# Adding neighbouring scan states by accumulating DMA before TensorE sums them

### Which function is being tuned?

```python
def step(h, inp):
    d_t, B_t, C_t, x_t = inp
    dA = jnp.exp(d_t[..., None] * A)
    h = dA * h + (d_t * x_t)[..., None] * B_t[:, None, :]
    y = jnp.einsum('ben,bn->be', h, C_t)      # sum over the 16 states
    return (h, y)
...
y = ys.transpose(1, 0, 2) + D_skip * xi
y = y * jax.nn.silu(z)
return y @ out_proj_w
```

### What does the change do?

After every second state (n = 1, 3, ..., 13), GpSimd starts a DMA that adds the product of the state before it to the newer one in SBUF, both halves at once (128 partitions of 1024 float32). TensorE adds that sum four units after the unit of GpSimd's multiply, where it used to add each state two units after. States 14 and 15 are still added singly. Two tables of units are new; the combining of experts, the second feed-forward product and the convolution are cut into pieces that lie in neighbouring units, without leaving out work.

```diff
+PAIRS = (NS // 4, NS // 4 - 1)
...
 MISC = {
-    "F_T": 0, "F_P": 1, "F_H0": 2, "C_out": 3, "F_H1": 4, "F_H2": 5, "F_H3": 6, "C_T": 7, "C_router": 8,
-    "C_rank": 10, "F_Q": 11, "A_T": 13, "A_xi0": 14, "A_xi1": 15, "A_z0": 16, "A_z1": 17, "F_out": 19, "A_dt": 21, "A_BC": 22,
-    "A_dd0": 23, "A_dd1": 24,
+    "F_T": 0, "F_P": 1, "F_H0": 2, "C_out": 3, "F_H1": 4, "F_H2": 5, "F_H3": 7, "C_T": 6, "C_router": 8, "C_rank": 9, "F_Q": 11, "A_T": 13, "A_xi0": 15, "A_xi1": 17, "A_z0": 18, "A_z1": 19, "F_out": 23, "A_dt": 21, "A_BC": 22, "A_dd0": 24, "A_dd1": 25,
 }
+COMBINE = (27, 29, 29, 29)
 WHEN = {
-    "C_last": 0, "C_gate": 2, "B_init": 3, "C_squares": 5, "C_norm": 6, "C_route": 9, "C_choose": 10, "C_expo": 10, "C_slots": 11,
-    "C_weigh": 12, "C_scatter": 12,
-    "E_gather": 22, "E_combine": 28,
-    "F_act": 9, "F_norm": 21,
-    "A_load": 7, "A_squares": 10, "A_norm": 11, "A_silu": 18, "A_one": 19, "A_gate": 20,
-    "A_split": 24, "A_soft": 25, "A_delta": 27, "A_dx": 27, "C_store": 28, "C_rows": 29,
+    "C_last": 0, "C_gate": 2, "B_init": 3, "C_squares": 3, "C_norm": 5, "C_route": 9, "C_choose": 10, "C_expo": 14, "C_slots": 11, "C_weigh": 14, "C_scatter": 12, "E_gather": 20, "E_stats": 29, "F_act": 9, "F_norm": 24, "A_load": 7, "A_squares": 7, "A_norm": 12, "A_silu": 25, "A_one": 21, "A_gate": 21, "A_split": 24, "A_soft": 27, "A_delta": 29, "A_dx": 29, "C_store": 28, "C_rows": 29,
 }
...
                                        op=ALU.mult).then_inc(hc_ready, 1)
+                if n % 2 == 1 and n < NS - 1:
+                    pool.wait_ge(hc_ready, s.count("B", NS * NH, (n + 1) * NH))
+                    pool.dma_start(out=hc[:, total % NC_BUF, :, :], in_=hc[:, (total - 1) % NC_BUF, :, :],
+                                   accum_op=ALU.add).then_inc(paired[n // 2 % 2], 16)
...
             def add_state(s, k, half):
-                if k % 2 == 0:
-                    return
-                if s.has("B") and k > 1:
-                    stage, n = "B", k // 2 - 1
-                elif s.has("C") and k == WHEN["C_last"] + 1:
-                    stage, n = "C", NS - 1
+                if s.has("B") and k % 4 == 3 and k > 3:
+                    stage, n = "B", k // 2 - 2
+                    pe.wait_ge(paired[n // 2 % 2], 16 * (PAIRS[n // 2 % 2] * s.chunk("B") + n // 4 + 1))
+                elif s.has("C") and k in (0, WHEN["C_last"] + 1):
+                    stage, n = "C", NS - 2 + (k > 0)
+                    pe.wait_ge(hc_ready, s.count(stage, NS * NH, n * NH + half + 1))
                 else:
                     return
-                pe.wait_ge(hc_ready, s.count(stage, NS * NH, n * NH + half + 1))
                 add = pe.matmul(state_bank[half][:, :], ident[:, :], hc[:, s.count(stage, NS, n) % NC_BUF, half, :],
                                 start=False, stop=(n == NS - 1))
                 if half == NH - 1:
-                    add.then_inc(added, 1)
+                    add.then_inc(added, 1 if stage == "C" else 2)
...
-                            if k == MISC[name]:
+                            if k == MISC[name] - 1:
                                 bank_free(name, s)
                                 pe.wait_ge(halo_ready, s.count("A", 1, 1))
-                                for tap in range(NTAP):
+                                for tap in range(2):
+                                    pe.matmul(misc[:, :], w_taps[:, tap, half * P:(half + 1) * P],
+                                              shifted_columns[:, tap:tap + T], start=(tap == 0), stop=False)
+                            if k == MISC[name]:
+                                for tap in range(2, NTAP):
```

More of the change, by code:

```diff
@@ L286, in build @@
             sem("carried"), sem("added"))
+        paired = [sem(f"paired{b}") for b in range(2)]
         y_ready, ss2_ready, ms2_ready, rstd2_ready, hn_ready, acc_init = (
@@ L520, in iteration @@
                                 bass.IndirectOffsetOnAxis(ap=slot[q][:, c, j:j + 1], axis=0)).then_inc(gathered, 16)
-                    if s.has("E") and k == WHEN["E_combine"] + 1:
+                    if s.has("E") and k == WHEN["E_stats"] + 1:
                         pool.wait_ge(mv_ready, s.count("E", NJ, NJ))
@@ L912, in iteration @@
                                           stop=True).then_inc(misc_filled, 1)
-                        if k == MISC["F_Q"]:
+                        if k == MISC["F_Q"] - 1:
                             bank_free("F_Q", s)
                             pe.wait_ge(h_act, s.count("F", 1, 1))
-                            for f in range(NQ):
-                                last = pe.matmul(misc[0:RANK, :], w_u2[:, f, :], h_ffn[:, f, :], start=(f == 0),
+                            for f in range(2):
+                                pe.matmul(misc[0:RANK, :], w_u2[:, f, :], h_ffn[:, f, :], start=(f == 0), stop=False)
+                        if k == MISC["F_Q"]:
+                            for f in range(2, NQ):
+                                last = pe.matmul(misc[0:RANK, :], w_u2[:, f, :], h_ffn[:, f, :], start=False,
                                                  stop=(f == NQ - 1))
@@ L931, in iteration @@
                         for half, name in enumerate(("A_xi0", "A_xi1")):
-                            if k == MISC[name]:
+                            if k == MISC[name] - 1:
                                 bank_free(name, s)
                                 pe.wait_ge(halo_ready, s.count("A", 1, 1))
-                                for tap in range(NTAP):
+                                for tap in range(2):
[3 more added lines that the diff above has]
+                                for tap in range(2, NTAP):
                                     last = pe.matmul(misc[:, :], w_taps[:, tap, half * P:(half + 1) * P],
-                                                     shifted_columns[:, tap:tap + T], start=(tap == 0),
+                                                     shifted_columns[:, tap:tap + T], start=False,
                                                      stop=(tap == NTAP - 1))
@@ L1036, in tile_hidden, with combine @@
                                       op=ALU.mult).then_inc(hid_ready, 1)
-            def combine(s):
+            def combine(s, part):
                 q = s.parity("E")
[L1041 to L1046, removed]
+                if part == 0:
+                    dve.wait_ge(gathered, s.count("E", 16 * TOPK * NJ, 16 * TOPK * NJ))
+                    dve.wait_ge(acc_init, s.count("E", 1, 1))
+                c, first = divmod(2 * part, NJ)
+                if c > 0:
+                    dve.wait_ge(combined, s.count("E", TOPK * NJ, 2 * part - NJ + 2))
+                for j in (first, first + 1):
+                    if True:
                         dve.scalar_tensor_tensor(out=acc[q][:, j, :], in0=y_sel[:, c, j, :], scalar=weight[q][:, c, j:j + 1],
@@ L1171, in stage_a @@
                 q = s.parity("A")
-                if k == WHEN["A_silu"]:
-                    for half in range(NH):
+                for half in range(NH):
+                    if k == TAKE[f"A_xi{half}"] + 1:
                         dve.wait_ge(conv_ready, s.count("A", NH, half + 1))
@@ L1218, in iteration @@
                         q = s.parity("E")
-                        if k == WHEN["E_combine"]:
-                            combine(s)
+                        for part in range(4):
+                            if k == COMBINE[part]:
+                                combine(s, part)
+                        if k == WHEN["E_stats"]:
                             dve.wait_ge(combined, s.count("E", TOPK * NJ, TOPK * NJ))
                             layer_norm_stats(acc[q], stats, stats_ready)
-                        if k == WHEN["E_combine"] + 1:
+                        if k == WHEN["E_stats"] + 1:
                             layer_norm_aggregate(stats, mv, mv_ready)
```

### Where does the old version spend its time?

How to read it: one execution, slowest core, us unless ns; L and a number is a source line. 1 busy time by engine, 2 the same in 40 slices (tenths; PEclk the granted TensorE clock), 3 DMA queues, 4 the chain that set the end, 5 groups by cost and what they waited for, 6 DMA issues and landing times. The chain is left out here.

```text
span 1165.5 us, 14857 instructions
## 1 busy us (share of the span) xinstructions
PE 933.5 (80%) x4488; PEld 581.5 (50%) x4488; DVE 828.9 (71%) x1257; ACT 526.8 (45%) x1159; POOL 598.4 (51%) x593
## 2 busy tenths in 40 slices
PE   3458567888988898898979897989889979778715
PEld 1123233565556555664655555656555557566601
DVE  2198888888798778977887878877897994333210
ACT  1534634634563645454555555465636333423301
POOL 1166557546674468537664657455854772331051
PEclk9679888999998999899989899999999999898956
DMA  4110113446444545443454435445444554465400
GB/s 120 37 64 37 55 45 134 144 163 224 147 149 147 172 146 184 146 168 124 157 177 156 158 134 192 152 139 176 161 163 163 185 186 127 144 210 167 131 27 10
DMA packets 81537, 160.73 MB, mean 138 GB/s; under 512 B 12337, under 2 KB 55442, under 8 KB 81458
## 3 DMA queue, kind: packets, MB, share of 16 engines
q1 hardware_dynamic: 77362, 151.38, 39.5%
q0 software_dynamic: 4096, 8.40, 2.3%
HBM read 143.35 MB, written 16.38 MB: 137 GB/s over the span
## 5 line engine op out<-in xcount | busy, mean ns | idle before, releaser
L563 POOL TENSOR_TENSOR hc<-h,c_rows 128x512 f32<-128x512 f32 x256 | 326.3, 1286 | 215.5 <-DVE h L1015 174.9
L1015 DVE TENSOR_TENSOR_SCAN h<-decay,carry,bank 128x512 f32<-128x512 f32 x256 | 327.6, 1280 | 26.0 <-issue 0.9
L842 PE MATMUL bank<-hc,ident 128*128 128x512 f32 x512 | 275.1, 640 | 0.0
L1007 DVE TENSOR_TENSOR bank<-dx,bank 128x512 f32<-128x512 f32 x256 | 176.9, 691 | 18.5 <-PE bank L779 10.1
L798 PEld LDWEIGHTS bank<-xsT,w_tile 128*128 128x128 f32 x960 | 128.8, 205 | 93.7 <-issue 84.1
L1024 DVE SCALAR_TENSOR_TENSOR th_gate<-th_gate,bank 128x512 f32<-128x512 f32 x120 | 81.4, 678 | 131.4 <-ACT th_gate L625 131.0
L798 PE MATMUL bank<-xsT,w_tile 128*128 128x128 f32 x960 | 143.2, 296 | 34.5 <-DVE th_gate L1024 21.0
L593 ACT ACTIVATE decay<-delta,a_neg 128x512 f32<-128x512 f32 x256 | 169.4, 713 | 0.1
L809 PE MATMUL bank<-xsT,w_tile 128*128 128x128 f32 x960 | 134.2, 286 | 0.0
L602 ACT ACTIVATE xsT<-bank,w_rms 128x128 f32<-128x128 f32 x120 | 44.0, 367 | 196.5 <-PE bank L789 196.5
L820 PE MATMUL bank<-w_tile,hid 128*128 128x128 f32 x960 | 129.7, 279 | 1.7 <-DVE hid L1035 1.7
(11 more groups left out here) (156 smaller groups left out, 1009.4 us busy)
## 6 DMA issues: line engine op xcount, KB each, us to landing
w_tile<-in_L_attn_experts SPq DMA_DIRECT2D x120, 768.0 KB, 4.4
c_rows<-c_dram SPq DMA_DIRECT2D x64, 512.0 KB
xs<-xs_dram SPq DMA_DIRECT2D x120, 64.0 KB, 3.9
ys_dram<-ys SPq DMA_DIRECT2D x120, 64.0 KB, 4.2
x_in<-in_L_attn_hidden_states SPq DMA_DIRECT2D x8, 256.0 KB, 3.0
out<-y_out SPq DMA_DIRECT2D x8, 256.0 KB, 2.4
xs_dram<-h SPq DMA_DIRECT2D x2, 960.0 KB, 6.4
xs_dram<-hn,slot POOLq DMA_INDIRECT x64
```

What stands on the lines that cost most here:

```text
L563: pool.tensor_tensor(out=hc[:, total % NC_BUF, half, :], in0=h[:, total % NHB, half, :], in1=c_rows[:, m % 2, n % 2 * T:(n % 2 + 1) * T], ...
L842: add = pe.matmul(state_bank[half][:, :], ident[:, :], hc[:, s.count(stage, NS, n) % NC_BUF, half, :], start=False, stop=(n == NS - 1))
L1007: dve.tensor_tensor(out=u_bank[:, :], in0=dx[q][:, half, :], in1=b_bank[:, :], op=ALU.mult).then_inc(u_ready, 1)
L1015: dve.tensor_tensor_scan(out=h[:, s.count("B", NS, n) % NHB, half, :], data0=decay[:, n % ND, half, :], data1=u_bank[:, :], initial=carry[ ...
```

### How fast was the old version?

| | before |
|---|---|
| time, median of 3 (range) | 1164.81 us (1163.7 to 1167.47) |
| time of the profiled execution | 1167.21 us |
| its span | 1165.5 us |
| TensorE matmul, busy | 933.5 us, 80% |
| VectorE, busy | 828.9 us, 71% |
| GpSimd, busy | 598.4 us, 51% |
| ScalarE, busy | 526.8 us, 45% |
| DMA, mean rate | 138 GB/s |

### What did the forecast say?

TensorE was taken to bound the kernel; 120 us of additions saved, two thirds counted, 80 us off, with nothing for new units or DMAs, gave 1085 us, between 1040 and 1140 us, chance 0.85 for faster.

### Faster or slower?

Change in run time: -0.5%.

The changed kernel takes 1163.84 us at the median of 20 executions (1148.05 to 1171.59), the kernel before 1166.43 us on the same footing. The ratio is 0.995, with a 95% interval of 0.9928 to 0.9972. The ratio leaves out the seven longest of the changed kernel's 20 executions as slow ones, although their clock, 0.863 to 0.869, is within that of the rest, 0.860 to 0.878. By the ratio about 6 us were gained, and by the medians of all 20 about 3 us, where 80 were forecast.

What follows compares the result with a forecast made beforehand.

Steps and rivals of the forecast that it cites:

- 80 were forecast: Whole kernel: the us expected to be gained, about two thirds of 120 us of TensorE busy time saved.
- TensorE bounds the kernel where the change acts: Middle of the run: TensorE busy 91 and 90 of each 100 us, VectorE 79 and 82, so TensorE is the limit.
- About two thirds of the 120 us: State additions on TensorE: 7 of every 16 go, 120 us of busy time, of which 80 us reach the time.
- TensorE at 78 busy us in 100: TensorE after the change: about 78 in 100, below VectorE, so the two take turns as the limit.
- The price of the DMAs: 56 accumulating DMAs of 512 KB: issue 55 us against 215.5 us of GpSimd idle time; DMA engine load up roughly a fifth.
- The landing should be hidden: Pair DMAs: landing takes 4.4 us, perhaps twice that; the pair is added about 14 us after its second multiply is due.
- The strongest way to the other side: Slow or queued DMAs: TensorE waits 4 us at each of 56 pairs, 224 us, giving about 1269 us; slower had chance 0.11.
- I give them nothing by themselves: Moved units and split stages: they shift work without removing any, so they were counted as no gain.

### Why was the prediction wrong?

The main cause: the accumulating DMAs cost more than the additions that they spare. With the DMAs left out and the additions spared all the same, the changed kernel ran at 0.9685 of the time before, with them at 0.995; that is 31 us for the DMAs. With every state added singly in the new units it ran at 0.9832, so sparing the additions is worth only 17 us. The new units and pieces, by themselves, gained 20 us, and without them the pairs made the kernel 16 us slower (1182.89 us, ratio 1.0136). The three differences add up to the -6 us by construction, -20 - 17 + 31, since each is taken from the one before; what bears them out is that the pairs with their DMAs cost 16 us in the old units and 31 - 17 = 14 us in the new ones.

**"TensorE bounds the kernel where the change acts": it did not alone.** The prediction read this from a busy share of 90 in 100. Taking 88.6 us of multiplies from VectorE, and nothing from TensorE, made the kernel before 42 us faster (ratio 0.964). How much that kernel would gain from a cut on TensorE alone stays open. What the waits suggest, and no run isolates, is a round: an expert tile and a state go through TensorE, ScalarE and VectorE in a fixed order of units with one or two buffers each, and a unit that is long on one engine makes the others wait. VectorE's largest wait, for ScalarE's tanh behind TensorE's gate matmul, was 131.0 us before and 131.4 us after.

**"About two thirds of the 120 us": the term was mis-sized.** Of 120 us of additions on TensorE, 80 us were to reach the time. The busy time of the additions did fall, by 112.3 us, close to the 120 forecast. But with 108.9 us of additions spared and no DMAs, only about 17 us reached the time, less than a sixth. The prediction expected TensorE at 78 busy us in 100; it stood at 83 and 86. The other matmuls grew by 57.1 us as the granted clock fell from 0.911 to 0.867 on the mean, and the idle time by 48.6 us. The trace of the changed kernel shows the link: after TensorE had stood idle for 3.20 us before the ranking matmul, the granted clock was 0.50, the lower of its two levels (1.2 GHz in place of 2.4), for the next 5 us, and a group of eight tile matmuls took 1.91 to 2.06 us in place of 1.06. First TensorE's timeline, then the busy time by stretch (TensorE, weight loads, VectorE, ScalarE, GpSimd, granted clock, DMA share and GB/s):

```profile
512.47 1.06 PE L809 MATMUL bank<-xsT,w_tile 128*128 128x128 f32 x8
...
520.27 0.18 PE L887 MATMUL bank<-mask,earlier 128*128 128x32 bf16 x1 [3.20 <-DVE mask L1088]
...
520.49 2.06 PE L798 MATMUL bank<-xsT,w_tile 128*128 128x128 f32 x8
522.33 1.91 PE L809 MATMUL bank<-xsT,w_tile 128*128 128x128 f32 x8
```

```profile
511.00:516.00 5.00, 3.79 (x29) 2.93 (x27) 1.00 (x1) 2.74 (x12) 1.68 (x2) 1.00 1.06 246
...
521.00:526.00 5.00, 5.00 (x25) 4.68 (x23) 4.74 (x9) 1.84 (x4) 2.68 (x3) 0.50 0.00 0
```

The Trainium skill says in "TensorE: Matmul & The Clock Gate", in Part 1 on the clock gate, that the throttled clock is the default and that activity releases it; the trace agrees, with 0.50 behind the idle stretch. In "Why this matters for your kernels" of "TensorE: Matmul & The Clock Gate", the Trainium skill advises to keep TensorE busy for the highest matmul throughput; by that advice, filling the gap should pay. In the kernel without the DMAs, idle matmuls put into this gap kept the clock up, and the time hardly moved: 1125.11 us against 1128.16 us, with overlapping intervals. At this one place the lower clock cost a few us at most; elsewhere that was not tried.

**The price of the DMAs was put at nothing in the sum.** The issue was put at 986 ns (939 measured) and set against GpSimd's idle time, as if it were hidden there. But with DMAs of 16 values in each row into a buffer that nobody reads, which cost the issue, its small packets and hardly any bytes, the kernel took 1143.11 us, a ratio of 0.979 against 0.9685 without them, or 12 us. How the issue comes to cost time is shown only in part. GpSimd's multiplies come later, and VectorE's operations with two SBUF operands can be longer beside them: in that run they took 1561 ns on the mean in place of 1194 for the activation of the convolution, and 524 in place of 451 for the combining. The Trainium skill says in "SBUF — State Buffer", section "Who interferes with whom", that a VectorE instruction with two SBUF inputs contends with a GpSimd instruction that reads SBUF; the traces agree, with one operation of VectorE in 3.28 us beside GpSimd's multiplies and in 0.69 us without them. With the pairs alone in the old units, eight combining operations took 6.71 us where they had taken 3.30, and TensorE's wait for VectorE's part of the expert tiles grew from 21.0 to 44.4 us. In the changed kernel, though, these two groups were only 4.1 us longer than without the DMAs, and with the idle matmuls in TensorE's gap they were 5.2 us longer at no loss of time. So contention is there, and what part of the 12 us it makes stays open.

The bytes cost 18 us more: with DMAs of the full size into a buffer that nobody reads the kernel took 1160.7 us, a ratio of 0.9942. The prediction saw the load on the DMA engines rise by a fifth and gave it no price; the bytes did rise by 18%, and the busy share of the engines by two fifths (from 0.45 and 0.51 to 0.67 and 0.70 in two stretches of the middle). With these full DMAs TensorE waited 20.9 us for expert weights in place of 10.8 with the small ones, and ScalarE 16.9 us for the next input in place of 11.0. In the changed kernel itself TensorE waited 10.7 us for weights and 12.3 us for the pairs.

**"The landing should be hidden": this held in the main.** A landing took 6.9 us at the median, within the 4.4 to twice that which was expected, and 9.9 us at the longest. TensorE waited for it for 12.3 us in all, in five waits. Full DMAs for which it never waits left the ratio at 0.9942 against 0.995, though by then it waited longer for weights. The strongest way to the other side, 4 us of waiting at each of 56 pairs, did not come; the loss came with the bytes and with the issue.

**"I give them nothing by themselves": the new units and pieces gained 20 us.** With them and all states added singly the kernel took 1145.95 us, ratio 0.9832; this too was a term put at nothing. It is what keeps the changed kernel from being slower than the one before, so that the time moved the way that was forecast owes nothing to the pairs and is luck. Two places in the new tables lose, taken together: with the ranking matmul a unit behind the routing again, and the squares of the input three units behind its load, the changed kernel took 1145.87 us, ratio 0.9816.

### What carries over to other kernels?

A busy share of 90% did not make TensorE the bound here, where several engines hand one item round in a fixed order. In such a kernel ask first what a cut on the next-busiest engine would give, and do not count on most of the cut: here 17 us came of 108.9. Work that is moved to DMA has prices beside its landing: the issue, which cost 12 us here although the issuing engine had idle time, and the bytes, which cost 18 us and for which other loads then wait. When a change has two parts, each alone tells what the sum hides: here -20 us and +16 us.

### What did the runs show of the hardware that was not expected?

The accumulating DMAs, from SBUF to SBUF, occupied the DMA engines longer for each byte than the transfers that SyncE issues; how much of it is waiting for one another is not known. From the DMA queues of the changed kernel's page:

```profile
q1 hardware_dynamic: 77362, 151.38, 40.6%
q0 software_dynamic: 12160, 37.76, 15.7%
```

Before, the second queue moved 8.40 MB in 2.3% of the engines' time. The pairs added 29.36 MB and 13.4 points, 0.46 points for each MB; the first queue takes 40.6 / 151.38 = 0.27. Part of the 18 us that the bytes cost may lie in this; that was not tried by itself.

Filling 3.2 us of TensorE's idle time with matmuls that nobody needs, once in each chunk, did not make the kernel slower: 1125.11 us with 25.5 us of them, 1128.16 us without.
